# Layer norms' reciprocal roots taken by ScalarE as exp(-0.5 ln v) instead of by GpSimd's power

## The diff under test

`rstd` moves from GpSimd's program to ScalarE's, where it is a logarithm and an exponential on 128 x 4 values. ScalarE has function tables to load: tanh needs one that lacks the logarithm, so loads are written in by hand, 11 in place of 4. ScalarE works in order, so the `rstd` calls are woven between its other work; in `feed_forward` and in the convolution, the halves' first tanh now come behind the second `turned`. GpSimd keeps only the two roots of its own residual copies (`plain_root`), and its `c_base` sums wait for all eight tiles of the sublayer's second norm (`ln_out`). `c_diag` is no longer behind two roots. Some semaphores are shared under new names, with the same order.

```diff
 # gpsimd
-            def rstd(second=0, h=0, merged=False):
-                norms[0] += 1
-                pool.wait_ge(sem("ln_var"), norms[0])
-                i, out = (1, 2) if merged else (0, second)
-                scale, shift = (1.0 + EPS, EPS * EPS) if merged else (1.0, EPS)
-                then(pool.tensor_scalar(ln_ve[:, i, half(h)], ln_mv[:, second, half(h), 1], scale, shift, ALU.mult, ALU.add))
-                power(ln_r[:, out:out + 1, half(h)], ln_ve[:, i:i + 1, half(h)], HALF).then_inc(sem("ln_r"), 1)
...
-            for h in range(2):
-                rstd(1, h)
             pool.wait_ge(sem("m_out_psum"), 1)
             for k in range(PE_TAPS):
                 last = pool.tensor_scalar(c_diag[:, k], cst("ident"), cst("c_dw")[:, k:k + 1], None, ALU.mult)
...
             for i, name in enumerate(("c_out_b", "c_pw2_b", None)):
-                pair()
+                pool.wait_ge(sem("ln_out"), 2 * T + HALF * (2 * i + 4))
                 pool.wait_ge(sem("c_x"), 2 * i + 2)
                 row = cst(name) if name else c_row[:, 1]
                 pool.tensor_tensor(c_base, c_x[:, i % 2], row.unsqueeze(1).to_broadcast([P, T, C]), ALU.add)\
                     .then_inc(sem("c_base"), 1)
 # scalar
+            def rstd(second=0, h=0, merged=False):
+                norms[0] += 1
+                act.wait_ge(sem("ln_var"), norms[0])
+                out = 2 if merged else second
+                scale, shift = (1.0 + EPS, "eps2") if merged else (1.0, "eps")
+                act.activation(ln_ve[:, 1, half(h)], ln_mv[:, second, half(h), 1], ACT.Ln, scale=scale, bias=cst(shift))\
+                   .then_inc(sem("ln_log"), 1)
+                act.wait_ge(sem("ln_log"), norms[0])
+                act.activation(ln_r[:, out, half(h)], ln_ve[:, 1, half(h)], ACT.Exp, scale=-0.5).then_inc(sem("ln_r"), 1)
...
             def feed_forward(n, name):
-                act.wait_ge(sem("c_weights"), 1)
-                for h in range(2):
-                    turned(h, ACT.Identity, c_in, C, cst(f"c_{name}_ng", 0, C), cst(f"c_{name}_nb", 0, C))
+                if n == 0:
+                    act.wait_ge(sem("c_weights"), 1)
+                    rstd(0, 0, True)
+                    rstd(1, 0)
+                    placed()
+                else:
+                    act.preload_act_table_set("natural_log_exp_and_others")
+                    rstd(0, 0)
+                    rstd(1, 0)
+                    rstd(0, 1)
+                turned(0, ACT.Identity, c_in, C, cst(f"c_{name}_ng", 0, C), cst(f"c_{name}_nb", 0, C))
+                if n == 0:
+                    rstd(0, 1, True)
+                rstd(1, 1)
+                act.preload_act_table_set("exp_and_others")
+                turned(1, ACT.Identity, c_in, C, cst(f"c_{name}_ng", 0, C), cst(f"c_{name}_nb", 0, C))
+                for h in range(2):
                     for f in range(2):
                         i = 2 * h + f
                         bias = c_bias[:, 2 * n + f:2 * n + f + 1]
...
             feed_forward(0, "f1")
-            for h in range(2):
-                turned(h, ACT.Identity, c_in, C, cst("c_a_ng", 0, C), cst("c_a_nb", 0, C))
+            act.preload_act_table_set("natural_log_exp_and_others")
+            rstd(0, 0)
+            rstd(1, 0)
+            rstd(0, 1)
+            turned(0, ACT.Identity, c_in, C, cst("c_a_ng", 0, C), cst("c_a_nb", 0, C))
+            rstd(1, 1)
+            turned(1, ACT.Identity, c_in, C, cst("c_a_ng", 0, C), cst("c_a_nb", 0, C))
...
             attended(B - 1)
-            for h in range(2):
-                turned(h, ACT.Identity, c_in, C, cst("c_c_ng", 0, C), cst("c_c_nb", 0, C))
+            rstd(0, 0)
+            rstd(1, 0)
+            rstd(0, 1)
+            turned(0, ACT.Identity, c_in, C, cst("c_c_ng", 0, C), cst("c_c_nb", 0, C))
+            rstd(1, 1)
+            act.preload_act_table_set("exp_and_others")
+            turned(1, ACT.Identity, c_in, C, cst("c_c_ng", 0, C), cst("c_c_nb", 0, C))
+            for h in range(2):
                 act.wait_ge(sem("c_glu_psum"), h + 1)
                 act.activation(c_glut[:, h], PD[:, h * 512:h * 512 + HW], ACT.Tanh, scale=0.5, bias=c_bias[:, 5:6])\
                    .then_inc(sem("c_glut"), 1)
...
             feed_forward(1, "f2")
+            act.preload_act_table_set("natural_log_exp_and_others")
+            rstd(0, 0)
+            rstd(1, 0)
+            rstd(0, 1)
             experts(1)
```

More of the change, by code:

```diff
@@ L236, in then, with plain_root @@
                 pool.wait_ge(sem("pool_step"), steps[0])
-            norms = [0]
-            def rstd(second=0, h=0, merged=False):
-                norms[0] += 1
-                pool.wait_ge(sem("ln_var"), norms[0])
-                i, out = (1, 2) if merged else (0, second)
-                scale, shift = (1.0 + EPS, EPS * EPS) if merged else (1.0, EPS)
-                then(pool.tensor_scalar(ln_ve[:, i, half(h)], ln_mv[:, second, half(h), 1], scale, shift, ALU.mult, ALU.add))
-                power(ln_r[:, out:out + 1, half(h)], ln_ve[:, i:i + 1, half(h)], HALF).then_inc(sem("ln_r"), 1)
             def power(out, root, n):
                 return pool.tensor_tensor(out, root, cst("power").unsqueeze(2).to_broadcast([P, 1, n]), ALU.pow)
-            def plain_root():
-                pool.wait_ge(sem("ln_r"), norms[0])
+            def plain_root(norms):
+                pool.wait_ge(sem("ln_r"), norms)
                 then(pool.tensor_scalar(ln_ve[:, 0], ln_mv[:, 0, :, 1], EPS, None, ALU.add))
                 then(power(ln_r[:, 0:1], ln_ve[:, 0:1], T))
-            def pair():
-                for h in range(2):
-                    rstd(0, h)
-                    rstd(1, h)
             def every_c(a):
@@ L325, in _ @@
                 then(pool.tensor_scalar(c_row[:, i], cst(name), 0.5, None, ALU.mult))
-            for h in range(2):
-                rstd(0, h, True)
             def split(d):
@@ L378, in beside @@
                 elif n == 10:
-                    plain_root()
+                    plain_root(2)
                 elif n == 11:
@@ L401, in _ @@
             last.then_inc(sem("c_weights"), 1)
+            pool.wait_ge(sem("m_out_psum"), 2)
             pool.memset(c_pad, 0.0).then_inc(sem("cleared"), 1)
-            for h in range(2):
-                rstd(0, h, True)
-                rstd(1, h)
-            plain_root()
+            plain_root(8)
             normed(c_n, t4)
@@ L423, in _ @@
                             .then_inc(sem("c_p"), 1)
-            pair()
         @block.scalar
         def _(act):
-            turns = [0]
+            turns, norms = [0], [0]
+            def rstd(second=0, h=0, merged=False):
[7 more added lines that the diff above has]
+                act.activation(ln_r[:, out, half(h)], ln_ve[:, 1, half(h)], ACT.Exp, scale=-0.5).then_inc(sem("ln_r"), 1)
             def turned(h, func, dst, rows, scale=1.0, bias=0.0):
@@ L439, in _ @@
             act.preload_act_table_set("sqrt_and_others")
-            act.wait_ge(sem("gn_var"), 1)
-            act.activation(gn_sd[:], gn_var[:], ACT.Sqrt, bias=cst("eps")).then_inc(sem("gn_sd"), 1)
+            act.wait_ge(sem("stat_var"), 1)
+            act.activation(gn_sd[:], gn_var[:], ACT.Sqrt, bias=cst("eps")).then_inc(sem("stat_sd"), 1)
             act.wait_ge(sem("gn_rstd"), 1)
@@ L479, in _ @@
                    .then_inc(sem("samp_t"), 1)
-            act.wait_ge(sem("l1_var"), 1)
-            act.activation(l1_sd[:], l1_var[:], ACT.Sqrt, bias=cst("eps")).then_inc(sem("l1_sd"), 1)
+            act.wait_ge(sem("stat_var"), 2)
+            act.activation(l1_sd[:], l1_var[:], ACT.Sqrt, bias=cst("eps")).then_inc(sem("stat_sd"), 1)
             act.preload_act_table_set("exp_and_others")
@@ L493, in _ @@
             act.wait_ge(sem("l1_y_psum"), 1)
-            act.activation(dw_tanh[:], PB[0:2 * INNER, 0:HALF_POOL], ACT.Tanh, scale=0.5).then_inc(sem("dw_tanh"), 1)
+            act.activation(dw_tanh[:], PB[0:2 * INNER, 0:HALF_POOL], ACT.Tanh, scale=0.5).then_inc(sem("l1_tanh"), 1)
             act.wait_ge(sem("l1_gate_psum"), 1)
-            act.activation(gate_tanh[:], PB[0:2 * INNER, 512:512 + HALF_POOL], ACT.Tanh, scale=0.5).then_inc(sem("gate_tanh"), 1)
+            act.activation(gate_tanh[:], PB[0:2 * INNER, 512:512 + HALF_POOL], ACT.Tanh, scale=0.5).then_inc(sem("l1_tanh"), 1)
             act.wait_ge(sem("delta_psum"), 1)
@@ L500, in _ @@
                            PC[:, :].rearrange("p (a n) -> p a n", a=2)[:, :, 0:HALF_POOL], ACT.Tanh, scale=0.25, bias=bd_half[:])\
-               .then_inc(sem("sc_tanh"), 1)
+               .then_inc(sem("l1_tanh"), 1)
+            act.preload_act_table_set("natural_log_exp_and_others")
             act.wait_ge(sem("up_in_psum"), 1)
@@ L508, in _ @@
             act.activation(m_wc.rearrange("p d j -> p (d j)"), PC[:, 0:2 * DI], ACT.Copy).then_inc(sem("m_wc"), 1)
+            for h in range(2):
+                rstd(0, h, True)
```

(50 more changed lines are left out.)

## The computation

```python
def _ln(x, g, b):                     # inside the Conformer layer
    m = jnp.mean(x, axis=-1, keepdims=True)
    v = jnp.mean((x - m) ** 2, axis=-1, keepdims=True)
    return (x - m) * jax.lax.rsqrt(v + EPS) * g + b

def _ln_t(v, eps=1e-05):              # ahead of each layer
    m = jnp.mean(v, axis=-1, keepdims=True)
    s = jnp.var(v, axis=-1, keepdims=True)
    return (v - m) / jnp.sqrt(s + eps)

x = x + 0.5 * _ffn(_ln(x, g_ffn1, b_ffn1), f1_ng, f1_nb, ...)   # _ffn, _mhsa and _conv norm again
x = x + _mhsa(_ln(x, g_mhsa, b_mhsa), a_ng, a_nb, ...)
x = x + _conv(_ln(x, g_conv, b_conv), c_ng, c_nb, ...)
x = _ln(x + 0.5 * _ffn(_ln(x, g_ffn2, b_ffn2), f2_ng, f2_nb, ...), g_out, b_out)
```

## Where the time went without the edit

| | before |
|---|---|
| median of three runs | 501.54 us |
| the profiled execution's own time, its span | 500.18 us, 498.3 us |
| TensorE matmul busy | 377.0 us (76%) |
| VectorE busy | 329.6 us (66%) |
| ScalarE busy | 166.4 us (33%) |
| GpSimd busy | 208.3 us (42%) |
| GpSimd roots: add (L246) x24, power (L250) x26 | 5.3 us, 28.7 us |
| chain that ended last, by engine | PE 26%, DVE 22%, issue 7%, POOL 4%, ACT 3% |

### Its profile

One profiled execution on the slowest core, in us unless ns is written; L12 is line 12 of the kernel. 1 busy time (PEld: TensorE's weight loads), 2 busy tenths in 40 slices (PEclk: granted clock), 3 DMA queues, 4 the chain that ended last, 5 costly groups with the idle time before them and its releaser, 6 DMA issues.

```text
span 498.3 us, 5114 instructions
## 1 busy us (share of the span) xinstructions
PE 377.0 (76%) x1665; PEld 203.6 (41%) x1670; DVE 329.6 (66%) x694; ACT 166.4 (33%) x252; POOL 208.3 (42%) x174
## 2 busy tenths in 40 slices
PE   2979995894877777777669984956995774937994
PEld 1258873541323222233354431633653462525442
DVE  3084523569999999999554387483577697474266
ACT  2166443177755553556010002202461101401000
POOL 4176770106999984676380013430554103140000
PEclk9989996696799997999967995555598595555998
DMA  8500000000000000000000000000000000000000
GB/s 344 229 1 1 1 3 1 0 0 1 0 0 0 0 1 0 0 0 0 0 2 0 0 0 1 2 0 0 1 0 2 0 0 2 0 0 0 0 2 21
DMA packets 1462, 7.68 MB, mean 15 GB/s; under 512 B 288, under 2 KB 672, under 8 KB 928
## 3 DMA queue, kind: packets, MB, share of 16 engines
q1 hardware_dynamic: 1440, 7.40, 3.7%
HBM read 7.14 MB, written 0.26 MB: 15 GB/s over the span
## 4 chain that ended last, share of the span: by engine, by line
PE 26%; DVE 22%; issue 7%; POOL 4%; ACT 3%; DVEq 0%; POOLq 0%; PEldq 0%
PE psum_a L1523 3%; PE psum_b L1523 3%; DVE room L1141 2%; POOL ln_r L250 2%; PE psum_d L1555 2%; DVE ln_stats L824 2%; PE psum_a L1470 2%; DVE ln_aff L1018 2%; DVE ln_out L844 2%; ACT room L651 1%; DVE psum_a L900 1%; DVE psum_d L900 1%; PE psum_d L1490 1%; PE psum_d L1539 1%; PE psum_c L1539 1%
## 5 line engine op out<-in xcount | busy, mean ns | idle before, releaser
L356 POOL TENSOR_TENSOR room<-room 128x1024 f32<-128x1024 f32 x32 | 75.3, 2355 | 25.5 <-DVE room L908 22.6
L1422 PE MATMUL psum_b<-room,pack_g 128*128 128x512 f32 x128 | 63.4, 621 | 6.4 <-POOL room L356 3.6
L246 POOL TENSOR_SCALAR ln_ve<-ln_mv 128x4 f32<-128x4 f32 x24 | 5.3, 221 | 135.5 <-DVE ln_mv L827 135.1
L578 ACT ACTIVATE room<-psum_c 128x1024 f32<-128x1024 f32 x30 | 30.7, 1024 | 48.2 <-PE psum_c L1415 48.2
L1470 PE MATMUL psum_a<-pack_g,ln_out 128*64 128x128 f32 (+1 forms) x48 | 13.3, 419 | 35.5 <-DVE ln_out L844 35.5
L908 DVE TENSOR_TENSOR_SCAN room<-room,psum_a 128x1024 f32<-128x1024 f32 x16 | 36.6, 2287 | 3.5 <-DVE psum_a L900 2.7
L908 DVE TENSOR_TENSOR_SCAN room<-room,psum_d 128x1024 f32<-128x1024 f32 x16 | 36.6, 2287 | 3.4 <-DVE psum_d L900 2.7
L1422 PEld LDWEIGHTS psum_b<-room,pack_g 128*128 128x128 f32 x128 | 24.8, 199 | 31.1 <-issue 17.0
L570 ACT ACTIVATE room<-room,m_a 128x1020 f32<-128x1020 f32 x32 | 36.4, 1137 | 1.6 <-DVEq L894 1.6
L288 POOL TENSOR_TENSOR room<-room 128x768 f32<-128x768 f32 x8 | 22.5, 2830 | 21.1 <-ACT room L460 14.1
L250 POOL TENSOR_TENSOR ln_r<-ln_ve,pack_g 128x4 f32<-128x4 f32 (+1 forms) x26 | 28.7, 1103 | 2.2
(11 more groups left out here) (334 smaller groups left out, 824.8 us busy)
## 6 DMA issues: line engine op xcount, KB each, us to landing
pack_gc<-in_gc SPq DMA_DIRECT2D x1, 1593.0 KB, 14.2
pack_gm<-in_gm SPq DMA_DIRECT2D x1, 1196.0 KB, 10.8
pack_gm<-in_gm SPq DMA_DIRECT2D x1, 1192.0 KB, 16.5
pack_g<-in_g SPq DMA_DIRECT2D x1, 1109.0 KB, 6.1
pack_g<-in_g SPq DMA_DIRECT2D x1, 1012.0 KB, 8.5
pack_gx<-in_gx SPq DMA_DIRECT2D x1, 640.5 KB, 3.6
out<-room SPq DMA_DIRECT2D x2, 128.0 KB, 2.4
pack_low<-in_low SPq DMA_DIRECT2D x1, 224.0 KB, 8.5
```

The source lines that it names most:

```text
L356: pool.tensor_tensor(m_hc[:, k % 2], m_h[:, k % 2], m_cs[k], ALU.mult).then_inc(sem("m_hc"), 1)
L578: act.activation(m_cs[k], PC[:, :], ACT.Copy).then_inc(sem("m_cs"), 1)
L1422: last = pe.matmul(PB[:, h * 512:(h + 1) * 512], ident, m_hc[:, slot, h * 512:(h + 1) * 512], start=first, stop=last_one, skip_group_check ...
```

## Timing with the edit

The kernel now needs 1.5% less time.

| | before | changed |
|---|---|---|
| median, timed together | 501.54 us | 491.76 us |
| ratio of times, 95% interval | | 0.9845 (0.9812 to 0.9878) |
| the profiled execution's own time, its span | 500.18 us, 498.3 us | 496.02 us, 494.2 us |
| VectorE idle for the roots `ln_r` | 11.8 us in 14 waits | 3.0 us in 5 waits |
| ScalarE, GpSimd busy | 166.4, 208.3 us | 186.4, 177.8 us |

The ratio is a gain of 1.6% (1.2 to 1.9%), 7.8 us of 501.54 us. The two medians lie further apart, 9.8 us. The profiled execution of the changed kernel was its longest: the other four took 490.94 to 493.18 us. The experiments come back to that.

What follows compares the result with a forecast made beforehand. The prediction took a serial exchange between VectorE and GpSimd for the norms' roots as the bound. From 501.5 us it subtracted 7.3 (roots) and 1.6 (residual sum), added 0.9 (losses): 493.5 us, range 489.5 to 498.5.

Steps and rivals of the forecast that it cites:

- the shorter exchange for the reciprocal roots: Conformer layer norms: logarithm and exponential on ScalarE replace GpSimd's add and power; 8.1 us saved, 7.3 on the path.
- bare waits: Norms where VectorE idles 1.41 us for the root: some six, gap becoming about 0.7 us, 0.7 us each, 4.2 us.
- all short waits closed: Shorter gaps with VectorE work beside them close: three at the affine step give 1.9 us, some four others 0.5 each.
- its term of 1.6 us: Last normalisation, no longer stretched by the residual sum: 0.8 us each in two of three sublayers where TensorE waits.
- the late tanh is free: Feed-forwards and convolution: the tanh moved behind the second copy feeds products that start later; no loss counted.
- the table loads are off the path: Seven more loads of 1.28 us sit where ScalarE is idle; none counted in full.
- the 0.5 us that I set aside for one: Loss allowed for a tight table load on ScalarE: 0.5 us.
- GpSimd's diagonals: After the Mamba block they now run beside VectorE's moments: 0.4 us lost.
- The 0.9 us counted as lost: Sum of the forecast's losses: 0.5 us for a tight table load and 0.4 us for GpSimd's diagonals.

## Looking back

### Why the prediction was right, and which of its steps missed

The forecast was 493.5 us, faster by 8.0 us. Measured were 491.76 us against 501.54 us, 9.8 us apart as medians; the ratio of 0.9845 is a gain of 7.8 us, and a repeat gave 0.9824, 8.8 us.

**The main cause is the shorter exchange for the reciprocal roots.** In each norm VectorE takes the moments, another engine makes the root, and VectorE scales with it. Where VectorE has nothing else to do meanwhile (a bare exchange), GpSimd's add and power (0.19 and 1.01 us) left it idle 1.41 us. ScalarE's logarithm (0.30 us) and exponential (0.205 us) leave 0.60 us. VectorE's idle time for the roots fell from 11.8 us in 14 waits to 3.0 us in 5. That this length is on the path was shown by computing every root of the changed kernel twice: a bare gap grew to 1.17 us, the stages with norms by 3.2 us in all, and the kernel from 491.4 to 497.1 us. With only the wait of the residual sums added to the kernel before, and the roots left on GpSimd, it took 498.04 against 500.21 us; the roots carry the larger part. Stage by stage, the traces show the changed kernel 6.8 us shorter. The wait alone shortened the same stages by 1.1 us and the late tanh alone made them 0.6 us longer, which leaves an estimated 6.3 us for the roots; they were forecast at 7.3 us.

The Trainium skill, on its page "ScalarE: Activation LUTs", section "What ACT_TABLE_LOAD costs", gives an activation with a pointer bias about 280 ns plus 0.833 ns for each element of a partition, and one with immediates 186 ns plus the same. For four elements that is an estimated 0.283 and 0.189 us by that page; the trace has 0.297 and 0.205 us.

**The size of the bare waits was nearly right, their number less so.** I took six bare waits at 0.7 us, all on the path. There were five, each became 0.81 us shorter, and three of them paid in full: in the first feed-forward, the convolution and the output norms. The one in the attention's norms lies beside TensorE's own products: the stage did not change. The one in the second feed-forward was worth 0.23 us at most: that stage went from 13.57 to 13.06 us, the wait of the residual sums alone had brought it to 13.29 us, and with every root computed twice it stayed at 13.06 us. The norms ahead of the Mamba block gained nothing either: from the first moments to the transposes it is 3.75 us before and 3.74 us after. Against that, all short waits closed, as forecast.

**The residual sum was the right mechanism, and its term of 1.6 us was too large by the traces.** GpSimd's sum for the next residual ran beside VectorE's last four scalings of a sublayer and stretched them; the changed kernel lets it wait for them. I counted 0.8 us in each of two sublayers. In the convolution the four scalings went from 1.74 to 0.98 us, and the wait alone gave that stage 0.76 us. In the second feed-forward it gave 0.28 us, and taking the wait away again in the changed kernel cost nothing there, since TensorE was still busy with the other half's products. The timed differences are larger, 2.7 us for the wait alone (0.9 to 4.5 us) and 2.6 us for taking it away. About 1.6 us of each is in none of the stages with norms, compared one by one in the traces, and its cause stays open.

This contention stands in the Trainium skill too, page "GPSIMD Engine Reference", section "8. Key points": GpSimd shares its memory interfaces with VectorE, and they contend when a VectorE instruction is in a 2-port mode or has two inputs in on-chip memory. The rows agree that the two slow each other down: VectorE's scalings took 1.74 instead of 0.98 us. They do not show which port.

**The step that failed is that the late tanh is free.** The first half's tanh was moved behind ScalarE's copy of the second half, and I said that it feeds products that start later. In the first feed-forward it pushes VectorE's products into GpSimd's three residual operations. The two products that TensorE needs take 1.45 and 1.75 us, where one alone takes 0.69 us; TensorE waits 0.53 us, and the stage grows from 5.66 to 6.26 us. With the tanh moved alone in the kernel before, the same stage took 6.25 us. In the second feed-forward and in the convolution it is free.

**The step that the table loads are off the path held.** Each load takes 1.28 us, and the next instruction of ScalarE starts at once behind it where it has its input. With eight more loads, 10.2 us, the changed kernel took 495.4 us instead of 491.4 us, and the stages with roots grew by 1.6 us. The tightest places have 0.23 us to spare, so the 0.5 us that I set aside for one was not needed. The Trainium skill, page "ScalarE: Activation LUTs", section "What ACT_TABLE_LOAD costs", gives a load 1283 ns and adds a drain of 1380 ns, about 2.66 us for every switch. By that the seven added loads would be 18.6 us, an estimate. The load agrees. The drain does not show: in the kernel with the extra loads two in a row start at 385.71 and 387.00 us, and the activation behind them at 388.30 us. The measurement decides.

**GpSimd's diagonals cost nothing that the trace shows.** These are the diagonal matrices that GpSimd makes out of the convolution's taps. I counted 0.4 us lost after the Mamba block, where they now run beside VectorE's moments. But from the start of the second half's moments to the aggregation behind them it is 0.64 us with them and without. The stretch from the Mamba output products to the first product of the experts took 18.61 us before and, with TensorE at the higher clock level in both, 17.96 us in the changed kernel with the residual sums put back ahead of the scalings, which is the same code there: 0.65 us gained.

**That the sum came out so near is in part luck.** By the traces the roots, the residual sum and the tanh together were taken too high by about 1.5 us (an estimate: 7.3 against 6.9 us with the stretch after the Mamba block, 1.6 against 1.1 us, nothing against a loss of 0.6 us). The 0.9 us counted as lost for a tight load and for the diagonals, which the traces do not show, made up for more than half of it.

**What stays open.** The stages with norms behind the first expert layer became 6.8 us shorter in the traces, and that stretch 0.65 us, 7.4 us together; the repeat of the changed kernel measured 8.8 us (0.9824 of 500.21 us). The traced executions of the changed kernel ran TensorE at 1.2 GHz in the Mamba output products (6.33 instead of 3.79 us) and for one more unit of the attention, at a mean granted clock of 0.812; its other executions had 0.821 to 0.828 and were 3 to 5 us shorter. Part of what was measured is therefore which stages get 2.4 GHz, and how much wasn't isolated. For the same reason single effects under 1 us are read from the traces here and not from the times.

### What to carry to other kernels

A small serial step between two engines is worth what its consumer waits, so read the idle time in front of the consumer at each place, and then ask whether the engine behind it was waiting too: of five equal gaps of 1.41 us here, three paid in full, one at most 0.23 us and one nothing. A root of two short instructions on ScalarE (0.30 and 0.205 us) beat GpSimd's add and power (0.19 and 1.01 us), and the table loads that it needed cost nothing here, as each fitted in a wait that was there anyway, by 0.23 us in the tightest places. Work that is moved off a critical moment, the late tanh here, has to be checked against what the shared neighbour does at the new moment.

### What the runs showed of the hardware that was not expected

Two VectorE products of 128x512 beside GpSimd's element-wise operations took 1.45 and 1.75 us, where one alone takes 0.69 us, and GpSimd's last operation took 1.59 instead of 1.27 us. Two table loads in a row took 1.28 us each, and the activation behind them started without a further pause. Executions of one and the same program differed by over 4 us (491.04 and 495.84 us), with a mean granted clock of 0.821 and 0.812.
